# Two attentions of the last layer as one pipeline of 16 batches, with four stacks for q and k

### Which function is being tuned?

```python
def _mha(xq, xk, xv, Wq, bq, Wk, bk, Wv, bv, Wo, bo, causal):
    q = jnp.einsum('bsd,hde->bhse', xq, Wq) + bq[None, :, None, :]
    k = jnp.einsum('bsd,hde->bhse', xk, Wk) + bk[None, :, None, :]
    v = jnp.einsum('bsd,hde->bhse', xv, Wv) + bv[None, :, None, :]
    scores = jnp.einsum('bhqe,bhke->bhqk', q, k) * scale
    if causal:
        scores = jnp.where(mask, scores, jnp.finfo(scores.dtype).min)
    w = jax.nn.softmax(scores, axis=-1)
    out = jnp.einsum('bhqk,bhke->bhqe', w, v)
    return out.transpose(0, 2, 1, 3).reshape(...) @ Wo + bo
h = _mha(x, x, x, ..., causal=True)
out = _mha(h, encoder_k, encoder_v, ..., causal=False)
```

### Which lines change?

`attention16` takes a list of jobs, one for each batch, each with its weights, mask, biases, source and destination. L0a and L2a get 8 jobs; the two attentions of the last layer become one call with 16 jobs, and the second's weights are loaded at its start (`attn_now`). `BUF` goes from 3 to 4. The constant rows are copied by the sync queue from `ones16`, now 256 long and set once in the first stage; GpSimd's memsets of `v`'s padding stand first in the block.

```diff
-BUF, VBUF, PBUF = 3, 4, 3
+BUF, VBUF, PBUF = 4, 4, 3
...
+class Job:
+    def __init__(self, at, W, kv_self=False, mask=None, bias=None, out_bias=None, src=None, dst=None):
+        self.at, self.W, self.kv_self, self.bias, self.out_bias = at, W, kv_self, bias, out_bias
+        self.causal, self.src, self.dst, self.add, self.mask = mask == "causal", src, dst, dst is None, mask
...
+    ROWS = 16 * BUF * (1 + mask_row)
...
+            def rows_of_ones(i):
+                ones = k.ones16[0:NPART, :].unsqueeze(1).to_broadcast([NPART, H, S])
+                sp.dma_start(k6[i][RN:RS, :, :], ones).then_inc(rows_set, 16)
+                if mask_row:
+                    sp.dma_start(q6[i][RN - 1:RN, :, :], ones[0:1, :, :]).then_inc(rows_set, 16)
...
+            ahead(0)
+            ahead(1)
+            for i in range(BUF - first_stage):
+                rows_of_ones(i)
+            first = 0 if jobs[0].kv_self else 1
+            stack(0, first)
+            stack(0, 1 - first)
             stack(1, 0)
             stack(1, 1)
...
+            if first_stage:
+                rows_of_ones(BUF - 1)
+            ahead(2)
+            if attn_now is not None:
+                to, at, n = attn_now
+                sp.dma_start(k.attn_w[to][:, 0:n, :], dram["attn_w"][:, at:at + n, :]).then_inc(attn_loaded, 16)
...
-            def constant_rows(i):
-                if mask_row:
-                    nc.gpsimd.memset(q6[i][RN - 1:RN, :, :], 1.0).then_inc(q_row_set, 1)
-                    gp.wait_ge(q_row_set, i + 1)
-                nc.gpsimd.memset(k6[i][NPROD * DH:RS, :, :], 1.0).then_inc(k_rows_set, 1)
-                gp.wait_ge(k_rows_set, i + 1)
-
-            constant_rows(0)
+            for i in range(VBUF):
+                nc.gpsimd.memset(vv[i][:, :, :, DH + 1:HP], 0.0).then_inc(v_padded, 1)
+                nc.gpsimd.memset(vv[i][:, :, :, DH:DH + 1], 1.0).then_inc(v_padded, 1)
...
-                    attention16(nc, k, dram, "L3a", k.attn_w[1], kv_self=True, mask="causal", bias=0, out_bias=2,
-                                add=False, dst=h, attn_next=(0, AT_L3B, AW))
-                    attention16(nc, k, dram, "L3b", k.attn_w[0], norm=False, bias=1, out_bias=3, src=h)
+                    own = [Job(b, k.attn_w[1], kv_self=True, mask="causal", bias=0, out_bias=2, dst=h) for b in range(B)]
+                    context = [Job(b, k.attn_w[0], bias=1, out_bias=3, src=h) for b in range(B)]
+                    attention16(nc, k, dram, "L3a", own + context, attn_now=(0, AT_L3B, AW))
```

More of the change, by code:

```diff
@@ L193, in _ @@
             link(nc.gpsimd.memset(k.ones[:, :], 1.0))
+            link(nc.gpsimd.memset(k.ones16[:, :], 1.0))
         @block.vector
@@ L279, in late_lengths, with attention16 @@
         link(g.tensor_scalar(k.mask2[:, b, :], keysf[:, :], lensf[:, b:b + 1], MASKED, ALU.is_ge, ALU.mult))
-def attention16(nc, k, dram, name, W, kv_self=False, norm=True, mask=None, bias=None, out_bias=None,
-                add=True, src=None, dst=None, attn_next=None):
+class Job:
+    def __init__(self, at, W, kv_self=False, mask=None, bias=None, out_bias=None, src=None, dst=None):
+        self.at, self.W, self.kv_self, self.bias, self.out_bias = at, W, kv_self, bias, out_bias
+        self.causal, self.src, self.dst, self.add, self.mask = mask == "causal", src, dst, dst is None, mask
+def attention16(nc, k, dram, name, jobs, attn_next=None, attn_now=None):
     st = Stage(nc, name)
@@ L306, in attention16 @@
     v_padded, attn_loaded = sem("v_padded"), sem("attn_loaded")
-    q_row_set, k_rows_set = sem("q_row_set"), sem("k_rows_set")
+    rows_set = sem("rows_of_ones_set")
     first_stage = name == "L0a"
@@ L310, in attention16 @@
         late_loaded, lens_loaded, bias_stacked = sem("late_loaded"), sem("lens_loaded"), sem("bias_stacked")
-    if mask == "pair":
+    n_jobs = len(jobs)
+    pair_mask, mask_row = jobs[0].mask == "pair", jobs[0].mask == "batch"
+    cross = [b for b in range(n_jobs) if not jobs[b].kv_self]
+    cross_no = {b: c for c, b in enumerate(cross)}
+    if pair_mask:
         raw_loaded, mask_made = [sem(f"mask{i}_loaded") for i in range(2)], sem("mask_made")
-    causal = mask == "causal"
-    mask_row = mask == "batch"
     RN = NPROD * DH + mask_row
@@ L345, in attention16, with token_slot, key_slot @@
     pM2 = [m[:, :].rearrange("p (a n) -> p a n", a=2) for m in pM]
+    made_by = {b: i for b in range(n_jobs) for i in range(b)
+               if jobs[b].src is not None and jobs[i].dst is jobs[b].src and jobs[i].at == jobs[b].at}
     scale = DH ** -0.5
-    LASTB = B - 1
-    def token_slot(i):
+    LASTB = n_jobs - 1
+    def token_slot(b, i):
         qt, hp = divmod(i, H // 2)
-        return qt, 2 * hp, P if causal and qt == 0 else S
-    def key_slot(j):
+        return qt, 2 * hp, P if jobs[b].causal and qt == 0 else S
+    def key_slot(b, j):
         g, r = divmod(j, 4)
         kt, hh = divmod(r, 2)
-        return g, kt, hh, P if causal and kt == 1 else 0
+        return g, kt, hh, P if jobs[b].causal and kt == 1 else 0
     def shifted(b, i):
@@ L365, in real @@
     def real(b):
-        return 0 <= b < B
+        return 0 <= b < n_jobs
     with st.ctx, nc.Block() as block:
@@ L371, in load @@
             def load(b):
-                if b >= 2:
-                    sp.wait_ge(v_ready, b - 1)
-                sp.dma_start(ctxT[b % 2][:, :, :], dram["ctxT"][:, :, b * S:(b + 1) * S]).then_inc(ctx_loaded[b % 2], 16)
+                c, at = cross_no[b], jobs[b].at
+                if c >= 2:
+                    sp.wait_ge(v_ready, cross[c - 2] + 1)
+                sp.dma_start(ctxT[c % 2][:, :, :], dram["ctxT"][:, :, at * S:(at + 1) * S])\
+                  .then_inc(ctx_loaded[c % 2], 16)
             def load_mask(b):
@@ L397, in stack @@
                 if mask_row and x:
-                    sp.wait_ge(k_rows_set, min(b, BUF - 1) + 1)
                     row = k.mask2[0:1, b:b + 1, :].to_broadcast([1, H, S])
@@ L404, in stack_max, with ahead @@
                 sp.dma_start(q6[b % BUF][RN:RS, :, :], mT[:, :]).then_inc(m_stacked[b % BUF], 16)
[L406 to L416, removed]
+            def rows_of_ones(i):
[3 more added lines that the diff above has]
+                    sp.dma_start(q6[i][RN - 1:RN, :, :], ones[0:1, :, :]).then_inc(rows_set, 16)
+            def ahead(b):
+                if b in cross_no:
+                    load(b)
+                if pair_mask and real(b):
+                    load_mask(b)
+            ahead(0)
[5 more added lines that the diff above has]
+            stack(0, 1 - first)
             stack(1, 0)
             stack(1, 1)
[L419 to L427, removed]
+            if first_stage:
[4 more added lines that the diff above has]
+                sp.dma_start(k.attn_w[to][:, 0:n, :], dram["attn_w"][:, at:at + n, :]).then_inc(attn_loaded, 16)
+            for b in range(1, n_jobs + 1):
+                ahead(b + 2)
                 stack_max(b - 1)
-                if b + 1 < B:
+                if b + 1 < n_jobs:
                     stack(b + 1, 0)
@@ L476, in _ @@
                 built = Chain(gp, st.sem("late_built"))
-            order = (0, 1) if kv_self else (1, 0)
+            order = (0, 1) if jobs[0].kv_self else (1, 0)
             for x in order:
@@ L481, in _ @@
             split(1, 1)
[L482 to L487, removed]
             if first_stage:
                 late_masks(nc, k, built)
-            for b in range(1, B + 1):
+            for b in range(1, n_jobs + 1):
                 split_max(b - 1)
-                if b + 1 < B:
+                if b + 1 < n_jobs:
                     split(b + 1, 0)
@@ L501, in _, with kv_of @@
         def _(pe):
+            def kv_of(b):
+                return ctxT[cross_no[b] % 2] if b in cross_no else xT
             def project_x(b):
@@ L510, in project_q @@
             def project_q(b):
+                W = jobs[b].W
+                if attn_now is not None and b and W is not jobs[b - 1].W:
+                    pe.wait_ge(attn_loaded, 16)
                 pe.wait_ge(xT_copied, b + 1)
@@ L518, in project_k @@
             def project_k(b):
-                if not kv_self:
-                    pe.wait_ge(ctx_loaded[b % 2], 16 * (b // 2 + 1))
-                kv = xT if kv_self else ctxT[b % 2]
+                W, kv = jobs[b].W, kv_of(b)
+                if b in cross_no:
+                    pe.wait_ge(ctx_loaded[cross_no[b] % 2], 16 * (cross_no[b] // 2 + 1))
                 for f in range(2):
@@ L528, in project_v @@
             def project_v(b):
-                kv = xT if kv_self else ctxT[b % 2]
+                W, kv, bias = jobs[b].W, kv_of(b), jobs[b].bias
                 for t in range(QT):
@@ L534, in project_v @@
                     if bias is not None:
-                        last = nc.tensor.matmul(pM2[1][:, t, :], k.ones16[0:NPART, :], k.brow3[0:NPART, bias, :],
```

(80 more changed lines are left out.)

1 line of the change is left out of this document (removed).

### Where does the old version spend its time?

One profiled execution on the slowest core, in us unless ns is written; L12 is line 12 of the kernel. 1 busy time (PEld: TensorE's weight loads), 2 busy tenths in 40 slices (PEclk: granted clock), 3 DMA queues, 4 the chain that ended last, 5 costly groups with the idle time before them and its releaser, 6 DMA issues. The chain is left out here.

```text
span 2675.3 us, 36769 instructions
## 1 busy us (share of the span) xinstructions
PE 2317.3 (87%) x13970; PEld 1812.9 (68%) x13970; DVE 987.3 (37%) x2223; ACT 763.3 (29%) x1727; POOL 578.0 (22%) x687
## 2 busy tenths in 40 slices
PE   5999899888889999995888599999948997998884
PEld 3565788776678888883554588898845664554763
DVE  5554342225423100007554422221244553555433
ACT  1445211221222222220445111111113442555111
POOL 5410022430002222214110111121113113110074
PEclk8999889998989999997899599999978998999797
DMA  6652114772122566665452312211116634652156
GB/s 143 103 77 26 67 52 154 239 239 93 40 81 83 212 246 230 231 217 86 66 72 26 146 28 78 96 69 73 70 73 73 88 50 64 80 66 52 38 178 204
DMA packets 117404, 288.10 MB, mean 108 GB/s; under 512 B 17549, under 2 KB 84753, under 8 KB 107378
## 3 DMA queue, kind: packets, MB, share of 16 engines
q1 hardware_dynamic: 102034, 248.67, 37.0%
q0 software_dynamic: 15200, 37.12, 4.2%
HBM read 207.54 MB, written 31.06 MB: 89 GB/s over the span
## 5 line engine op out<-in xcount | busy, mean ns | idle before, releaser
L1494 PE MATMUL L2f_pU<-L2f_tileT,L2f_weights 128*128 128x256 f32 (+1 forms) x1536 | 284.7, 346 | 1.9 <-DVE L2f_tileT L1578 1.9
L1494 PEld LDWEIGHTS L2f_pU<-L2f_tileT,L2f_weights 128*128 128x128 f32 x1536 | 254.6, 192 | 30.1 <-DVE L2f_tileT L1578 2.6
L1841 ACT ACTIVATE L1f_hidden<-L1f_pU,L1f_weights 128x128 f32<-128x128 f32 (+1 forms) x304 | 109.8, 412 | 317.4 <-PE L1f_pU L1494 317.4
L1506 PE MATMUL L1f_pY<-L1f_weights,L1f_hidden 128*128 128x256 f32 x880 | 196.0, 379 | 0.0
L1585 DVE TENSOR_TENSOR L2f_hidden<-L2f_gate,L2f_pU 128x256 f32<-128x256 f32 (+1 forms) x192 | 72.4, 377 | 335.0 <-ACT L2f_gate L1836 335.0
L1506 PEld LDWEIGHTS L1f_pY<-L1f_weights,L1f_hidden 128*128 128x128 f32 x880 | 164.8, 190 | 21.1
L1494 PE MATMUL L1f_pU<-L1f_tileT,L1f_weights 128*128 128x128 f32 (+1 forms) x960 | 148.2, 314 | 25.0 <-issue 25.0
L1494 PEld LDWEIGHTS L1f_pU<-L1f_tileT,L1f_weights 128*128 128x128 f32 x960 | 135.3, 195 | 39.7 <-issue 30.3
L1506 PE MATMUL L2f_pY<-L2f_weights,L2f_hidden 128*128 128x256 f32 x640 | 141.9, 379 | 0.0
L1836 ACT ACTIVATE L2f_gate<-L2f_pU 128x256 f32<-128x256 f32 (+1 forms) x192 | 66.9, 349 | 244.1 <-PE L2f_pU L1494 244.1
L1506 PEld LDWEIGHTS L2f_pY<-L2f_weights,L2f_hidden 128*128 128x128 f32 x640 | 119.8, 190 | 15.3
(11 more groups left out here) (701 smaller groups left out, 4371.6 us busy)
## 6 DMA issues: line engine op xcount, KB each, us to landing
L1f_weights<-in_L1f_w SPq DMA_DIRECT2D x32, 2052.0 KB, 8.7
L0f_weights<-in_L0f_w SPq DMA_DIRECT2D x33, 1152.0 KB, 5.5
L2f_weights<-in_L2f_w SPq DMA_DIRECT2D x8, 3072.0 KB, 11.0
L3f_weights<-in_L3f_w SPq DMA_DIRECT2D x32, 384.0 KB, 3.8
L0a_k<-L0a_partsk SPq DMA_DIRECT2D x48, 128.0 KB, 7.0
L0a_q<-L0a_partsq SPq DMA_DIRECT2D x48, 128.0 KB, 4.6
L2a_k<-L2a_partsk SPq DMA_DIRECT2D x48, 128.0 KB, 6.9
L2a_q<-L2a_partsq SPq DMA_DIRECT2D x48, 128.0 KB, 4.9
```

Of the source, the lines that this page charges most:

```text
L1494: last = nc.tensor.matmul(pU[q % NB][:, half, 0:n], w[:, at:at + P], rows, start=(c == 0), stop=(c == KC - 1))
L1506: last = nc.tensor.matmul(pY[u.i % 2][:, n, :], hid[u.i % 2][:, blk, n * P:(n + 1) * P], w[:, f.up + blk * D:f.up + (blk + 1) * D], start= ...
L1841: nc.scalar.activation(hid[u.i % 2][:, blk, 0:n], pU[q % NB][:, half, 0:n], f.func, bias=w[:, at:at + 1]).then_inc(h_ready, 1)
```

### How fast was the old version?

| what | value |
|---|---|
| time, median of 3 runs | 2684.8 us (2681.36 to 2689.94) |
| the profiled execution: own time, span | 2676.96 us, 2675.3 us |
| TensorE busy | 2317.3 us (87%) |
| TensorE weight loads busy | 1812.9 us (68%) |
| VectorE busy | 987.3 us (37%) |
| ScalarE busy | 763.3 us (29%) |
| GpSimd busy | 578.0 us (22%) |

### What happened to the run time?

Change in run time: -2.2%.

The changed kernel took 2623.99 us (median of 4 runs, 2620.92 to 2628.56) beside 2686.39 us (median of 4, 2681.36 to 2689.94) for the kernel before. The ratio is 0.9776, 95% interval 0.9753 to 0.9799: faster by 62.4 us. The profiled execution of after took 2620.92 us itself, its span is 2619.2 us; TensorE was busy for 88% of it.

The account below looks back on a forecast made before the run. The prediction took TensorE at full granted clock to bound the steady part of each of the last layer's two attentions. It summed 2684.8 - 51 (seam) - 6 (fourth stack) = 2628 us, range 2614 to 2641.

Parts of the forecast that it names:

- The seam: Between the last layer's two attentions: 52.3 us from last self-attention scores to first cross-attention scores become about 1.4, saving some 51 us.
- the drain's arithmetic: At the end of the last layer's self-attention: 40.9 us of TensorE work fits into the first two cross batches, costing nothing more.
- The 22 us: Last layer's attentions: a full batch takes about 22 us, with TensorE busy 20.9 us at full granted clock.
- The fourth stack: In three attention pipelines: copies of the next batch start earlier, saving 2 us in each, 6 us in all.
- The rows of ones: GpSimd's 3.5 us memsets become transfers; both stand ahead of the first scores behind other waits, so nothing was counted.
- The strongest way to the other side: Last layer: clock 0.62 throughout without the pause, cross batches 109 us longer, kernel about 2740 us; slower overall given 0.02.

### Why was the prediction right, and which of its terms were not?

The change made the kernel faster by 62.4 us (2686.39 to 2623.99 us). The main cause is that the seam between the last layer's two attentions is gone: with the merge alone (one pipeline of 16 batches, but three stacks and GpSimd's memsets as before) the kernel took 2647.31 us, and the two attentions 407.0 us in the trace instead of 439.7. The second cause is the fourth stack, the third the copied rows. Along the order merge, fourth stack, copied rows, the stretches of the traces in which something is edited (the start with layer 0's attention, layer 2's attention, the stretch up to the last layer's first scores, the last two attentions) sum to 1502.5, 1469.3, 1446.2 and 1434.3 us: 33, 23 and 12 us. The prediction had 51, 6 and 0. Its sum, 57 us, came near the 62.4 by luck in part: the seam was put some 18 us too high and the other two terms together some 29 us too low, and in the profiled executions the other stretches took back 12 us.

**The seam, 51 us forecast, 33 to 36 measured.** The mechanism was right: the drain, the context load, the first projections and stacks of the second attention left the path, and the interval between two batches at the seam fell from 63.9 to 23.9 us. The step that failed was that the drain's arithmetic would cost nothing because a full batch had room for it, and that full batches take about 22 us. The 22 us came from windows that do not follow the batches; the mean over the cross-attention, 178.1 us for 8 batches, gives the same only because it holds short batches. Measured from one batch's last maximum to the next, full cross batches took 24.85 us, but the last batch of the self-attention 18.6 us, the first of the cross-attention 12.8 (from its first scores, 2255.6 us, to its maxima at 2268.4) and the second 19.7. With the merge alone these three became full ones of 25.1, 24.8 and 24.6 us: 6.5, 12.0 and 4.9 us of the 51 went back, and the third cross batch, 28.6 us before and 25.2 after, returned 3.4, which leaves 31. Undoing the merge alone in the changed kernel cost 36.0 us in the trace (399.6 to 435.6).

**The fourth stack, 6 us forecast, 23 to 27 measured.** Putting the number of stacks, `BUF`, back to 3 in the changed kernel (2647.77 us instead of 2623.99) cost 15.4 us in the attention of layer 2 and 11.6 in the last two; with the memsets kept in both, the fourth stack brought 17.2 and 7.1. The prediction read the waits of TensorE's two queues that no record explained in one attention (21.1 us), took a small part of them, 2 us, and gave three pipelines the same. The trace of the run with three stacks shows what they are: the sync queue holds the q copies 2.5 us until the key scores of the oldest batch are done, the 13 copies then take 8.4 us to issue, and TensorE starts the next batch when the last has landed (1337.5 and 1337.62 us). In layer 2 that is a loop of 24.8 us. By this account a batch takes the longer of the loop and its TensorE work, and so the gain differs by attention: layer 2 has 22.4 us of work and fell to 22.7 a batch; the cross-attention fell from 24.85 to 23.9; layer 0, with its mask matmuls, took 29.5 us per batch before and after and got nothing from it. In layer 2 with three stacks the granted clock was 0.94 in three of the four batches from the fourth to the seventh, which took 26.4 to 27.2 us, and 1.00 in the other and in all four with four stacks. These four batches took 105.5 us with three stacks and 91.0 with four: at full clock the loop makes some 8 us of that, and the other 6 go with the lower clock. That the loop explains all attentions is argued from these lengths; no run shortened the loop in another way.

**The rows of ones, nothing forecast, 7 to 12 us measured.** The prediction held that memsets and copies both stand behind other waits. What it did not look at is the engine beside them: in layer 2 two of VectorE's instructions took 6.35 us next to the memsets and 0.73 without, and TensorE then waited 6.3 us for VectorE. With the memsets back in the changed kernel (2629.96 us, which the times alone do not part from 2623.99) they took 5.46 us, and the attention 4.6 us longer. At the front of the last layer a small VectorE instruction took 2.87 us beside the first memset and 0.35 in the changed kernel, and the first scores came 3 us earlier relative to the layer ahead. Only with three stacks did the copied rows cost something in the last attentions (411.2 us against 407.0 with memsets). The trace puts it in two batches: in the second TensorE waits 2.23 us for copies of k instead of 0.83, and the third takes 28.9 us at a granted clock of 0.88 instead of 25.8 at 1.00. What set that clock stays open.

**The strongest way to the other side** that the prediction named was that TensorE would be granted no full clock without the pause at the seam, for some 109 us more. It did not come: the granted clock was 1.00 in each window from the second batch to the last scores of the merged pipeline.

**What the trace has and the sum does not.** Between layer 0's feed-forward part and layer 2's scores, where hardly anything is edited, the profiled execution of after was 15.6 us longer than that of before, and its end 3.5 us shorter; so the profiled spans differ by 56.1 us and not by the 68 us of the edited stretches. (The profiled execution of before was 9.4 us below the median of its kernel, that of after 3.1 us, and so the medians differ by 62.4.) The six traces give 964.2 to 980.6 us there. The 15.6 us are 5.2 ahead of layer 1's first scores, 6.2 in layer 1's attention and 4.2 behind it. Layer 1's attention, in windows from its first scores, in the kernel before:

```profile
657.20:754.30 97.10, 77.68 (x357) 63.87 (x355) 46.00 (x132) 25.55 (x66) 0.00 (x0) 0.96 0.12 36
```

The changed kernel:

```profile
659.50:762.80 103.30, 83.82 (x357) 68.18 (x357) 45.99 (x133) 25.54 (x66) 0.00 (x0) 0.88 0.12 34
```

The work is the same (357 groups of matmuls), the granted clock 0.96 and 0.88. It goes with no single part of the change: with three stacks, or with the memsets back, this attention took 94.1 us at 0.99. Nor does it look like chance: the kernels that share the number of stacks and the way the rows are set agree (97.1 us before and with the merge alone, 103.3 and 103.2 us in the changed kernel and in it without the merge). With one trace of each kernel, what sets it stays open, and whether the 6 us are a price of the change does too.

### What carries over to other kernels?

Price a merge of two pipelines by the batch ends, not by windows: the idle seam goes, but the short batches at its two sides become full ones, and that is paid back. A ring of buffers adds a loop of its own (last reader, issue of the refill, landing, the slots up to the last reader again); compare it with the engine's work per batch in each stage that shares the code, for a buffer more gains the difference in one and nothing in another. A cheap instruction on an idle engine is not free if it runs beside another engine's instruction on a shared resource: look at the neighbour's duration, not only at who waits for it.

### What did the runs show of the hardware that was not expected?

A memset on GpSimd of one, three or four partitions by 4096 elements takes 3.5 us, and VectorE's tensor_scalar beside it stretches to the memset's end: 6.35 and 5.46 us for a pair that takes 0.73 alone. The Trainium skill (SBUF — State Buffer, section "Who interferes with whom") says that tensor_scalar can run in a mode that takes the port pair which VectorE shares with GpSimd, and that whichever starts first holds it for its whole instruction; the trace agrees, by the 6.35 us beside 0.73. The same section of the Trainium skill says that tensor_reduce never contends on trn2; four maxima just ahead of that pair took 2.69 us in before, with a memset beside them, and 2.69 us in after, without one, which agrees as well.

The same unedited stage ran at a granted clock of 0.88 to 0.99 in different kernels (103.3 and 94.1 us). Executions of one kernel differ as well: with the memsets back, the fastest took 2625.03 us at a mean granted clock of 0.934 and the slowest 2638.07 us at 0.927. So a comparison of two profiles can show some 9 us in a stage that no edit touches, and comparing several variants stage by stage keeps that apart from the edited stages. Whether the execution or the kernel sets the clock of that stage is not shown.
